# Experts' end of a two-layer block: grouped row loads, gates ahead of the scatter, rows numbered for 2 KB packets

## The edit

The gates are computed before the sorting scatter, and each sorted row carries them in two more columns (132 in place of 130). VectorE picks the gate of a row in the loop, adds the bias into a new tile `YT` and multiplies it by the gate into `YB`; TensorE waits for the bias alone (`y_biased`). Rows of `y_by_choice` are numbered so that four tokens of one partition lie next to each other (2 KB). A small count `TH` gives for each group the block after which all its rows are out; SyncE loads a group, in one DMA, as soon as both halves of that block have landed, into tiles that the loop does not use. VectorE adds a group in two operations of 128x512, and ScalarE's queue issues the stores.

```diff
--- before.py
+++ after.py
@@ -32,7 +32,7 @@
 BW = BT * P
 NBLK = TOP * NTOK // BW + E
 XTILES = BT * (NBLK + 1)
-XW = C + 2
+XW = C + 4
 PAD_ID = TOP * NTOK
 NEG = -1.0e30
 
@@ -228,7 +228,7 @@
         o += NT * P
 
 
-        gru_t = ([BIG[:, 8256 + GW * k:8256 + GW * k + GW] for k in range(3)]
+        gru_t = ([BIG[:, NT * XW + NTOK + GW * k:NT * XW + NTOK + GW * k + GW] for k in range(3)]
                  + [BIG[:, 14600 + GW * k:14600 + GW * k + GW] for k in range(3)] + [SM2[:, GW * k:GW * k + GW] for k in range(2)])
         tg_t, tv_t, ta_t, hh_t = gru_t[0:2], gru_t[2:4], gru_t[4:6], gru_t[6:8]
         alphaT_ready, alphaTs_ready, o_ready, x1_ready = sem("alphaT_ready"), sem("alphaTs_ready"), sem("o_ready"), sem("x1_ready")
@@ -315,10 +315,16 @@
         o += BT * XW
         YB = [BIG[:, o + P * i:o + P * i + P] for i in range(BT)]
 
-        YR = [[BIG[:, 1024 * i + 512 * j:1024 * i + 512 * j + 512].rearrange("p (t c) -> p t c", t=TG)
-               for j in range(TOP)] for i in range(NG)]
-        IDT = sb("IDT", [P, BT, 2])
-        IDN = sb("IDN", [P, BT, 2])
+        YG = [a[:, 1024 * i:1024 * i + 1024].rearrange("p (j n) -> p j n", j=TOP)
+              for a in (BIG[:, NTOK:2 * NTOK], SM[:, 0:NTOK]) for i in range(NG // 2)]
+        THC, TH, THI = sb("THC", [P, NG, NTOK // BW]), sb("TH", [P, NG]), sb("THI", [P, NG], I32)
+        IDT = sb("IDT", [P, BT, XW - C])
+        IDN = sb("IDN", [P, BT, XW - C])
+        GAT = sb("GAT", [P, BT, 3])
+        YT = [sb(f"YT{t}", [P, P])[:, :] for t in range(BT)]
         DST = sb("DST", [P, BT, 2])
         DSTI = sb("DSTI", [P, BT], I32)
         IDS = sb("IDS", [P, XTILES])
@@ -338,6 +344,7 @@
         xi_ready, xi_used, x_turned, xT_ready = sem("xi_ready"), sem("xi_used"), sem("x_turned"), sem("xT_ready")
         idx_ready, y_copied, y_sent, y_in = sem("idx_ready"), sem("y_copied"), [sem(f"y_sent{t}") for t in range(BT)], [sem(f"y_in{g}") for g in range(NG)]
         out_ready = sem("out_ready")
+        rows_gated, y_biased, whole_ready = sem("rows_gated"), sem("y_biased"), sem("whole_ready")
         y_seen, loads_seen = sem("y_seen"), sem("loads_seen")
         BLR = sb("BLR", [P, E])
         gap_ready, gap_exp = sem("gap_ready"), sem("gap_exp")
@@ -429,6 +436,8 @@
             meet(sp, 4)
             sp.dma_start(MW2, moe_w2).then_inc(ld_w2, 16)
 
+            sp.wait_ge(whole_ready, 1)
+            whole = [sp.value_load(THI[0:1, g:g + 1], min_val=E - 1, max_val=NBLK) for g in range(NG)]
             sp.wait_ge(ff_ready, NG - 1)
             sp.wait_ge(ends_ready, 1)
             blocks = sp.value_load(BII[0:1, E - 1:E], min_val=E, max_val=NBLK)
@@ -440,18 +449,18 @@
             with sp.Fori(0, blocks) as k:
                 sp.wait_ge(xi_used, k + 1)
                 sp.dma_start(XI, block_rows(k + 1)).then_inc(xi_ready, 16)
+            y_groups = y_dram[0:TOP * NTOK, :].rearrange("(j g p t) c -> g p j (t c)", j=TOP, g=NG, t=TG)
+            for g in range(NG):
+                for t in range(BT):
+                    sp.wait_ge(y_sent[t], whole[g] * 16 + 16)
+                    sp.sem_inc(loads_seen, 1)
+                sp.dma_start(YG[g], y_groups[g]).then_inc(y_in[g], 16)
             sp.wait_ge(xi_ready, blocks * 16 + 16)
             sp.sem_inc(loads_seen, 1)
             for t in range(BT):
                 sp.wait_ge(y_sent[t], blocks * 16 + 16)
                 sp.sem_inc(loads_seen, 1)
-            for g in range(NG):
-                for j in range(TOP):
-                    src = y_dram[j * NTOK + g * GW:j * NTOK + (g + 1) * GW, :].rearrange("(t p) c -> p t c", p=P)
-                    sp.dma_start(YR[g][j], src).then_inc(y_in[g], 16)
-            for g in range(NG):
-                sp.wait_ge(out_ready, g + 1)
-                sp.dma_start(out_v[:, g * TG:(g + 1) * TG, :], ACC[:, g * TG:(g + 1) * TG, :]).then_inc(st_out, 16)
             sp.wait_ge(st_out, 16 * NG)
 
         @block.gpsimd
@@ -542,6 +551,7 @@
 
             pool.wait_ge(ft_out, 16 * NFILL)
             pool.wait_ge(pos_ready, 1)
+            pool.wait_ge(rows_gated, 1)
             pool.wait_ge(xl_ready, 4)
             def sort_row(n):
                 pool.indirect_dma_start(xs_dram, bass.IndirectOffsetOnAxis(ap=PJI[:, n // TOP, n % TOP:n % TOP + 1], axis=0),
@@ -980,7 +990,7 @@
                     pe.wait_ge(xi_ready, k * 16 + 32)
                     turn_block()
                     for t in range(BT):
-                        pe.wait_ge(y_copied, k * BT + 1)
+                        pe.wait_ge(y_biased, k * BT + 1)
                         for f in range(NF):
                             if t == 0:
                                 pe.wait_ge(act_ready, k * NF + (f + 2))
@@ -1278,6 +1288,9 @@
                     for f in range(NF):
                         act.wait_ge(up_ready, k * NF + (f + 1))
                         A(HE[:, f, :], bank[f][:, 0:BW], ACT.Gelu, bias=co["b1"][:, e * NF + f:e * NF + f + 1]).then_inc(act_ready, 1)
+            for g in range(NG):
+                act.wait_ge(out_ready, g + 1)
+                act.dma_start(out_v[:, g * TG:(g + 1) * TG, :], ACC[:, g * TG:(g + 1) * TG, :]).then_inc(st_out, 16)
 
         @block.vector
         def _(dve):
@@ -1642,7 +1655,9 @@
                 st.wait()
                 st(V.reciprocal(G12[:, 0, :], G12[:, 0, :]))
                 st.wait()
-                st(V.tensor_tensor(G12[:, 1, :], G12[:, 1, :], G12[:, 0, :], ALU.mult))
+                st(V.tensor_copy(XL[:, :, C + 2:C + 3], G12[:, 0, :].unsqueeze(2)))
+                V.tensor_tensor(XL[:, :, C + 3:C + 4], G12[:, 1, :].unsqueeze(2), G12[:, 0, :].unsqueeze(2), ALU.mult).then_inc(rows_gated, 1)
+                st.wait()
 
             def scan(g):
                 r = g % 2
@@ -1694,9 +1709,9 @@
             scan(3)
             add_scan(2)
             positions()
+            gates()
             add_scan(3)
             x2_statistics(1)
-            gates()
             scan(4)
             rests(0)
             add_scan(4)
@@ -1794,6 +1809,17 @@
             dve.wait_ge(x3_done, NT)
             V.memset(cst[:, 9:10], 0.0).then_inc(phase_done, 1)
 
+            nw = NTOK // BW
+            st(V.tensor_tensor(THC[:, :, :], CUM[:, E - 1, TG - 1:NT:TG].unsqueeze(2).broadcast_to([P, NG, nw]),
+                               ro["iota_blk"].unsqueeze(1).broadcast_to([P, NG, nw]), ALU.is_gt))
+            st.wait()
+            st(V.tensor_reduce(TH[:, :], THC[:, :, :], AX_X, ALU.add))
+            st.wait()
+            st(V.tensor_scalar(TH[:, :], TH[:, :], BI[:, E - 2:E - 1], None, ALU.add))
+            st.wait()
+            V.tensor_copy(THI[:, :], TH[:, :]).then_inc(whole_ready, 1)
             def ff_add(i):
                 sl = slice(i * TG, (i + 1) * TG)
                 dve.wait_ge(ff_ready, i + 1)
@@ -1821,38 +1847,43 @@
 
             dve.wait_ge(ld_b2, 16)
             dve.sem_inc(y_copied, 1)
+            dve.sem_inc(y_biased, 1)
             dve.sem_inc(idx_ready, 1)
             dve.wait_ge(x_turned, 1)
             V.tensor_copy(IDT[:, :, :], XI[:, :, C:XW]).then_inc(xi_used, 1)
             for e in range(E):
                 with dve.Fori(ends[e], ends[e + 1]) as k:
                     dve.wait_ge(x_turned, k + 2)
-                    dve.wait_ge(idx_ready, k * (3 + BT) + 1)
+                    dve.wait_ge(idx_ready, k * (6 + BT) + 1)
                     V.tensor_copy(IDN[:, :, :], XI[:, :, C:XW]).then_inc(xi_used, 1)
                     dve.wait_ge(xi_used, k + 2)
 
                     V.tensor_scalar(DST[:, :, 0], IDT[:, :, 1], float(e), float(NTOK), ALU.not_equal, ALU.mult).then_inc(idx_ready, 1)
-                    dve.wait_ge(idx_ready, k * (3 + BT) + 2)
+                    dve.wait_ge(y_copied, k * BT + 1)
+                    V.scalar_tensor_tensor(out=GAT[:, :, 0], in0=IDT[:, :, 1], scalar=float(e), in1=IDT[:, :, 2],
+                                           op0=ALU.is_equal, op1=ALU.mult).then_inc(idx_ready, 1)
+                    V.scalar_tensor_tensor(out=GAT[:, :, 1], in0=IDT[:, :, 1], scalar=float(e), in1=IDT[:, :, 3],
+                                           op0=ALU.not_equal, op1=ALU.mult).then_inc(idx_ready, 1)
+                    dve.wait_ge(idx_ready, k * (6 + BT) + 4)
                     V.tensor_tensor(DST[:, :, 1], DST[:, :, 0], IDT[:, :, 0], ALU.add).then_inc(idx_ready, 1)
-                    dve.wait_ge(idx_ready, k * (3 + BT) + 3)
+                    V.tensor_tensor(GAT[:, :, 2], GAT[:, :, 0], GAT[:, :, 1], ALU.add).then_inc(idx_ready, 1)
+                    dve.wait_ge(idx_ready, k * (6 + BT) + 6)
                     V.tensor_copy(IDT[:, :, :], IDN[:, :, :]).then_inc(idx_ready, 1)
                     for t in range(BT):
+                        dve.wait_ge(dn_ready, k * BT + (t + 2))
+                        V.tensor_tensor(YT[t], bank[5 + t][:, 0:P], B2R[:, e, :], ALU.add).then_inc(y_biased, 1)
                         dve.wait_ge(y_sent[t], k * 16 + 16)
```

(24 more changed lines are left out.)

## What the kernel has to compute

```python
logits = _ln(xf, router_ln_scale, router_ln_bias) @ router_w.T + router_b
probs = jax.nn.softmax(logits, axis=-1)
topw, topi = jax.lax.top_k(probs, K)                       # K = 2
topw = topw / jnp.sum(topw, axis=-1, keepdims=True)
gates = jnp.zeros((T, E)).at[jnp.arange(T)[:, None], topi].set(topw)
def expert(ls, lb, W1, B1, W2, B2):
    h = gelu(_ln(xf, ls, lb) @ W1.T + B1)
    return h @ W2.T + B2
ys = jax.vmap(expert)(...)                                 # all experts
out = jnp.einsum('te,etd->td', gates, ys)
x = x + attention_layer(xn) + out
```

## Baseline

| | us |
|---|---|
| median of 3 runs (lowest to highest) | 794.78 (794.22 to 796.01) |
| the profiled execution's own time | 796.43 |
| its span in the trace | 794.6 |
| busy PE / DVE / ACT / POOL | 631.4 / 542.6 / 464.6 / 421.0 |
| mean granted clock of PE, share of full | 0.895 |

### Its profile

One profiled execution on the slowest core, in us unless ns is written; L12 is line 12 of the kernel. 1 busy time (PEld: TensorE's weight loads), 2 busy tenths in 40 slices (PEclk: granted clock), 3 DMA queues, 4 the chain that ended last, 5 costly groups with the idle time before them and its releaser, 6 DMA issues.

```text
span 794.6 us, 16707 instructions
## 1 busy us (share of the span) xinstructions
PE 631.4 (79%) x5346; PEld 451.7 (57%) x5346; DVE 542.6 (68%) x1507; ACT 464.6 (58%) x1184; POOL 421.0 (53%) x385
## 2 busy tenths in 40 slices
PE   0588866878596388989877888898999999999950
PEld 0344454755353255656555665654566699999950
DVE  6989973764976478998898889856555444434328
ACT  2533303366487489978977898974342365565530
POOL 4875100490277789988987777755000055555430
PEclk9888976577788779998999999999999999999985
DMA  8053200000034985554445860002000022222239
GB/s 284 24 119 81 54 28 0 0 1 0 11 113 144 214 190 92 93 78 59 68 76 87 111 98 2 2 2 106 1 0 1 21 70 70 73 69 69 73 90 271
DMA packets 77796, 58.53 MB, mean 74 GB/s; under 512 B 6688, under 2 KB 73760, under 8 KB 77472
## 3 DMA queue, kind: packets, MB, share of 16 engines
q1 hardware_dynamic: 73312, 48.69, 27.9%
q0 software_dynamic: 4416, 8.99, 4.0%
HBM read 34.82 MB, written 22.83 MB: 73 GB/s over the span
## 4 chain that ended last, share of the span: by engine, by line
PE 27%; ACT 15%; DVE 13%; issue 8%; DMA 4%; POOL 1%; DVEq 1%; SPq 0%; POOLq 0%; ACTq 0%
ACT SM L1210 8%; PE PS L979 5%; PE PS L987 5%; DVE PS L1747 4%; DMA y_by_choice<-BIG,DSTI 3%; PE PS L958 3%; DVE NM L1751 3%; PE PS L919 3%; PE PS L920 3%; ACT SM L1221 2%; PE PS L895 2%; DVE ACC L1849 2%; ACT BIG L1203 2%; DVE RC L1760 1%; PE PS L966 1%
## 5 line engine op out<-in xcount | busy, mean ns | idle before, releaser
L1210 ACT ACTIVATE SM<-PS,NM 128x128 f32<-128x128 f32 x512 | 148.6, 387 | 42.4 <-DVE NM L1751 42.3
L598 POOL DMA_INDIRECT y_by_choice<-BIG,DSTI x72 | 69.3, 962 | 149.0 <-DVE BIG L1843 137.1
L579 POOL TENSOR_TENSOR SM<-SM,M 128x512 f32<-128x512 f32 x77 | 97.8, 1275 | 24.2 <-ACT SM L1221 23.3
L468 POOL TENSOR_TENSOR RS<-VE,MH 128x8 f32<-128x8 f32 (+1 forms) x25 | 41.4, 1660 | 108.2 <-DVE VE L1318 71.7
L1280 ACT ACTIVATE BIG<-PS,CO 128x256 f32<-128x256 f32 x144 | 63.7, 474 | 54.0 <-PE PS L979 54.0
L1751 DVE TENSOR_REDUCE NM<-PS 128x4 f32<-128x512 f32 x128 | 88.1, 689 | 3.4
L1747 DVE COPY_PREDICATED PS<-M,PS 128x512 f32<-128x512 uint32 x120 | 82.5, 687 | 5.2 <-PE PS L857 3.2
L547 POOL DMA_INDIRECT x_sorted<-BIG,PJI x64 | 67.5, 1055 | 29.6 <-issue 28.7
L1221 ACT COPY SM<-PS 128x512 f32<-128x512 f32 x128 | 80.1, 627 | 0.4 <-PE PS L867 0.2
L579 POOL TENSOR_TENSOR R<-SM,M 128x512 f32<-128x512 f32 x51 | 65.6, 1292 | 15.3 <-ACT SM L1221 14.9
L867 PE MATMUL PS<-M,SM 128*128 128x128 f32 x512 | 73.0, 288 | 0.0
(11 more groups left out here) (291 smaller groups left out, 1317.9 us busy)
## 6 DMA issues: line engine op xcount, KB each, us to landing
x_sorted<-SM SPq DMA_DIRECT2D x7, 715.0 KB, 6.0
BIG<-x_sorted SPq DMA_DIRECT2D x37, 130.0 KB, 2.2
BIG<-y_by_choice SPq DMA_DIRECT2D x16, 256.0 KB, 5.2
BIG<-k_parts SPq DMA_DIRECT2D x28, 144.0 KB
q_parts<-SM SPq DMA_DIRECT2D x8, 384.0 KB, 2.6
k_parts<-R SPq DMA_DIRECT2D x8, 384.0 KB, 3.2
BIG<-q_parts SPq DMA_DIRECT2D x32, 96.0 KB
BIG<-k_parts SPq DMA_DIRECT2D x32, 96.0 KB
```

The costliest lines, as they stand in the source:

```text
L579: nc.gpsimd.tensor_tensor(PC4[i % RT], PT4[i % RT], m2["maskcur"].unsqueeze(1).broadcast_to([P, HQ, P]), ALU.mult).then_inc(pc_ready, 1)
L598: pool.indirect_dma_start(y_dram, bass.IndirectOffsetOnAxis(ap=DSTI[:, t:t + 1], axis=0), YB[t], None).then_inc(y_sent[t], 16)
L1210: last = A(P4[i % R3][:, h, :], PSQ[i % 2][:, h, P:2 * P], ACT.Exp, bias=NM[:, i % 2, h:h + 1])
```

## On the chip

About level: a run takes 0.38% less time than it did.

| | before | changed |
|---|---|---|
| median of 20 runs, us | 795.73 | 792.33 |
| lowest to highest, us | 792.94 to 796.68 | 788.80 to 795.65 |
| span of the profiled execution, us | 794.6 | 790.7 |
| last scatter issued, to the end of the span, us | 767.8 to 794.6: 26.8 | 768.3 to 790.7: 22.4 |

The ratio is 0.9962 (95% interval 0.9950 to 0.9974): faster by 0.4%, 3.4 us, against a forecast of 11.8 us.

The account below looks back on a forecast made before the run. TensorE paces the loop, then DMA sets the tail's end (779 to 783). By waits: last scatter about 773, load 4.7, additions 1.4, store about 3 give 782; one microsecond of early delay makes 783.0 us, within 778 to 788.5.

Parts of the forecast that it names:

- The early loads: Ahead of the tail: groups already complete load while the expert loop still runs, so transfers start at about 761.
- groups whose rows are out are loaded during the last two or three blocks: End of the expert loop: complete groups load there, where the DMA share is 0.23.
- from about 761: Tail's DMA sum: 4.2 MB of loads from then and 2.1 MB of stores take 18 to 22 us, ending at 779 to 783.
- The rate of the tail: Tail's loads and stores: DMA moves 290 to 345 GB/s and sets the end.
- Shorter additions: VectorE in the tail: a group's two 128x512 additions cost 0.68 us each, 1.4 in place of 2.2 us.
- the earlier stores: Tail: stores no longer queue behind sixteen load issues; the last group's store takes about 3 us.
- 776.4 for the return of the first rows: Tail of the kernel before: last scatter lands at 770.1, first rows come back at 776.4.
- 4.7 us for the first load: Tail: the last group's load takes 4.7, as the first load of the kernel before.
- The added work of the loop: Expert loop: three tiny operations and two of 128x128 a block fit into VectorE's idle 1.66 us.
- The feared slowdown of 0.4 us a block: Expert loop: VectorE and the scatter's round trip lengthen 36 blocks, giving back 14 us, ending at 797; slower had chance 0.04.
- The early delay: Before the expert loop: the sorting scatter starts after the gates and the next norm moves with it, costing one microsecond.
- Contention: Last blocks: the early loads delay the last scatter to about 773.

## Looking back

### Why the prediction was wrong

The prediction was 783.0 us within 778 to 788.5; measured were 792.33 against 795.73 before (ratio 0.9962, interval 0.9950 to 0.9974). The direction was right, the size was more than three times too large.

**The main cause.** The early loads, on which most of the forecast rested, never happened. The tail still begins when the last scatter has landed, and the 0.4% come from a faster tail alone, 22.4 in place of 26.8 us from the last scatter's issue to the end: loads in 2 KB packets, with shorter additions behind them. A group is released after the last block that holds one of its rows, and these inputs give the last expert 144 rows, one block, with 11 to 21 rows of every group in it. So every group waits for the last of 36 blocks: the trace shows the first load at 770.65, right behind the last landing at 770.55, and a DMA share of 0.23 in the last blocks, as before. With the changed kernel made to wait for all scatters before its first load, it took 792.71 us (ratio to before 0.9958), the same as with the release. With the experts renumbered so that the one with 3254 rows (13 blocks) comes last, the same code issued its first load at 761.40 and took 786.5 us (ratio 0.9866, interval 0.9818 to 0.9914), while the kernel before with that renumbering stayed at a ratio of 1.0000.

**The step that failed: "groups whose rows are out are loaded during the last two or three blocks".** It took for granted that the last expert's rows spread over several blocks. No row of the profile showed that; it hangs on the data, and counting the routed rows would have told it. The sum that began its transfers "from about 761" should have begun them at 770.6. With 6.3 MB at the 375 GB/s that were then measured (16.8 us), and no latency counted, the end is no earlier than 787.5; it was 790.7.

**The rate of the tail: taken too low.** The prediction took 290 to 345 GB/s for loads and stores. With 2 KB loads the windows with full engines show 366 to 375. The measured gain needs this: with the loads put back to 512-byte packets (two loads for a group in place of one) and all else changed, the windows with full engines moved 336 to 344 GB/s, the window ahead of them 267 at a DMA share of 0.92, and the kernel took 795.82 us, a ratio of 0.9989 (0.9967 to 1.0010), no gain that can be told from none. Packet size and number of loads went together in that run. The Trainium skill says in "Perfetto Trace Analysis", section "DMA Optimizations", that DMAs under 2 KB carry a marked overhead for each transfer and that batching them into larger ones raises the throughput. Read for the packets of a load (the loads themselves carry 256 or 512 KB), the traces agree, with 290 GB/s before and 375 after in windows with full engines.

**Shorter additions: right in size, but worth little by themselves.** A group's two additions take 0.69 us each, 1.4 in place of 2.2 us, as forecast. In the kernel before, VectorE set the pace of the tail: once the first rows were in, its 64 operations ran 18.08 us with hardly a pause. SyncE issued its first store only behind all sixteen loads:

```profile
773.97 18.08 DVE L1849 SCALAR_TENSOR_TENSOR ACC<-BIG,G,ACC 128x128 f32<-128x128 f32 x64 [6.93 <-DMA BIG<-y_by_choice]
782.62 9.83 SPq L454 DMA_DIRECT2D out_x<-ACC  x8
```

By this row faster transfers alone should have gained little there, which was not run. In the changed kernel the additions came to wait for the transfers, so eight times 0.8 us did not turn into 6.4: with small packets, the shorter additions and the earlier stores (first issued at 776.4 in that run) together shortened the tail by 0.9 us, from 26.8 to 25.9. The forecast also misread one row of the kernel before: it took 776.4 for the return of the first rows and 4.7 us for the first load. VectorE's first addition starts at 773.97; the 4.70 us are those of the second group's second load.

**The added work of the loop: it fits, as forecast.** VectorE's wait in a block fell from 1.66 to 0.93 us and the steady period stayed at 3.73 us. The feared slowdown of 0.4 us a block did not come. From the loop's second transpose to the issue of the last scatter, the two traces of kernels with the old loop have 135.4 and 135.5 us, and the three with the new loop and no early loads 135.7, 136.6 and 136.9: 0.1 to 1.5 us of the tail's gain are given back there. Behind the second transpose the traces show 1.1 us of TensorE's waits for rows of `x_sorted` in each of the last two and none in the others; what delays these loads was not isolated.

**The early delay: its mechanism is there, its price open.** One microsecond was forecast for the sorting scatter's wait for the gates. GpSimd's first sorting scatter follows the cast of the positions by 2.06 us (208.01 to 210.07), 1.15 before (212.05 to 213.20), and ScalarE's wait for the next norm's root rose from 2.24 to 3.71 us. Whether that reaches the end could not be read, as the expert loop starts at 629.4 and 627.1 us in the two traces with the old stages ahead of it, and anywhere from 625.2 to 628.9 in the four with the new ones.

**Contention: confirmed where it could show.** The prediction had the early loads push the last scatter to about 773. With the large expert last, a scatter took 6.09 us in place of 2.40, in a window that moved 383 GB/s, and the last landed at 776. The Trainium skill says in "DMA: Bandwidth & Descriptors", section "Queues, rings and completion order", that a DMA engine goes round between its queues packet by packet. A scatter that shares the engines with the loads fits the longer 6.09 us; that the sharing goes by packets no run here shows. VectorE, in order behind those scatters, then set the end with sixteen additions from 771.2 to 781.9, and 786.5 us came out, not 783.

### What to carry to other kernels

Before pricing a release that hangs on data (a group, a bucket, an expert), count the data: a stage that ends with a bucket of one block releases everything at once. Here the release alone gained nothing and the order of the experts alone gained nothing; together they took the changed kernel from 792.3 to 786.5 us. When a tail is bound by DMA, ask of each edit whether it changes bytes, packet size or start time; while the packets were small, making the additions behind the transfers 6.4 us shorter bought 0.9 us here. Loads moved under a running loop lengthen the loop's own small round trips, so price that delay and everything queued in order behind it.

### What the runs showed of the hardware that was not expected

With saturated engines, 512-byte loads alone moved 290 GB/s (kernel before, 774 to 782 us, ahead of the first store), 512-byte loads and stores together 336 to 344 (the change with small packets), and 2 KB loads with 512-byte stores behind them 366 to 375. Under 2 KB loads an indirect scatter of 64 KB took 6.09 us from issue to landing, and the last one about 3.9; the same run shows 2.40 ahead of the loads.
